# Two-layer graph attention on 8,192 nodes: the mean row as a fixed slot of the list, powers issued inside lists, and four dense pieces of tile 0 placed ahead of layer 1's first list

### What does this kernel compute?

```python
def _L0_gnn_ref(h, adj, W, a):          # layer 1 is the same with h @ W
    Wh = h @ W.T
    a1, a2 = (a[:F_OUT], a[F_OUT:])
    src = Wh @ a1
    dst = Wh @ a2
    e = jax.nn.leaky_relu(src[:, None] + dst[None, :], negative_slope=0.2)
    scores = jnp.where(adj > 0, e, -9e15)
    attention = jax.nn.softmax(scores, axis=1)
    return jax.nn.elu(attention @ Wh)
...
h = jnp.maximum(_layernorm(x, axis=-1), 0.0)      # x: 8192 x 64, adj: 8192 x 8192 int32
x = x + _L0_gnn_ref(h, adj, L0_gnn_W, L0_gnn_a)
h = jnp.maximum(_layernorm(x, axis=-1), 0.0)
x = x + _L1_gnn_ref(h, adj, L1_gnn_W, L1_gnn_a)
```

### Which lines change?

The mean is now summed with a stationary operand of 128 columns, so that it stands on all partitions, and VectorE writes it into slot 0 of the three gather buffers; the list's rows follow from slot 1, and a penalty for slot 0 replaces the list's mean entry. Every job is one slot wider than its list, and some lists are two slots shorter. The store of the mean row goes, the scores row has a semaphore of its own, and layer 1's first gather waits for the table's rows alone. 14 of the 16 matmul groups of layer 1's mean are issued in step 67 instead of 15 in step 73. Three powers are issued inside a later list's gather, and in each step rows are copied ahead of the scores. Four of tile 0's eight pieces of layer 1 go ahead of the first job's scores; the other four follow in the first four jobs, where all eight had followed in the first eight.

```diff
-MEAN_ROW = WIDE
 KEYS = WIDE + 1
+LAST_ROW = WIDE - 1
...
+FRONT = 4
...
-ROOM = (30, 30, 24)
+ROOM = (31, 31, 25)
...
-UNITS = (Unit(1, 3, 30, 2, 11, 14, 16, 16), Unit(4, 4, 26, 2, 15, 18, 20, 20), Unit(8, 4, 22, 2, 18, 21, 23, 23),
+UNITS = (Unit(1, 3, 30, 2, 11, 14, 16, 16), Unit(4, 4, 25, 2, 15, 18, 20, 20), Unit(8, 4, 22, 2, 18, 21, 23, 23),
          Unit(12, 4, 24, 2, 21, 24, 26, 26), Unit(16, 4, 20, 2, 25, 28, 30, 30), Unit(20, 4, 20, 2, 29, 32, 34, 34),
-         Unit(24, 4, 18, 1, 32, 35, 37, 37), Unit(28, 4, 16, 1, 37, 39, 40, 40), Unit(32, 8, 24, 1, 44, 46, 47, 48),
-         Unit(40, 8, 22, 1, 52, 54, 55, 56), Unit(48, 4, 18, 1, 55, 57, 58, 58), Unit(52, 4, 16, 1, 59, 61, 62, 62),
+         Unit(24, 4, 18, 1, 32, 35, 37, 37), Unit(28, 4, 16, 1, 37, 39, 40, 40), Unit(32, 8, 22, 1, 44, 46, 47, 48),
+         Unit(40, 8, 20, 1, 52, 54, 55, 56), Unit(48, 4, 18, 1, 55, 57, 58, 58), Unit(52, 4, 16, 1, 59, 61, 62, 62),
...
-POW_AFTER = {4: (1,), 5: (2,), 6: (3,), 7: (4, 5, 6), 8: (7, 0), 9: (8,), 11: (9,), 12: (10,), 13: (11, 12, 13)}
+POW_IN = {8: (6,), 9: (0,), 10: (8,)}
+POW_AFTER = {4: (1,), 5: (2,), 6: (3,), 7: (4, 5), 8: (7,), 11: (9,), 12: (10,), 13: (11, 12, 13)}
...
-LAYER_1 = ((8, 9, 24, 12), (4, 6, 30, 16), (6, 8, 26, 14), (9, 10, 22, 12), (10, 12, 22, 12), (12, 14, 20, 10),
-           (2, 3, 22, 12), (1, 2, 26, 14), (0, 1, 30, 16), (3, 4, 24, 12))
+LAYER_1 = ((8, 9, 22, 12), (4, 6, 30, 16), (6, 8, 26, 14), (9, 10, 20, 12), (10, 12, 20, 12), (12, 14, 18, 10),
+           (2, 3, 22, 12), (1, 2, 25, 14), (0, 1, 30, 16), (3, 4, 24, 12))
...
-            def store_mean(l):
-                sp.wait_ge(mean_ready, l + 1)
-                sp.dma_start(tabs[l][MEAN_ROW:MEAN_ROW + 1, :], mean_wh[:, :]).then_inc(table_stored, 16)
-                sp.dma_start(scores_row[l].rearrange("(t p) -> t p", p=P), scores_t).then_inc(table_stored, 16)
+            def store_scores(l):
+                sp.wait_ge(scores_copied, l + 1)
+                sp.dma_start(scores_row[l].rearrange("(t p) -> t p", p=P), scores_t).then_inc(scores_stored, 16)
...
-            sp.wait_ge(table_stored, TABLE_1)
+            sp.wait_ge(scores_stored, 32)
...
-                        out=G[b][:, k * ROW:(k + 1) * ROW], out_offset=None, in_=tabs[JOBS[j].layer],
+                        out=G[b][:, (k + 1) * ROW:(k + 2) * ROW], out_offset=None, in_=tabs[JOBS[j].layer],
                         in_offset=bass.IndirectOffsetOnAxis(ap=idx[b][:, k:k + 1], axis=0),
-                        bounds_check=MEAN_ROW, oob_is_err=False).then_inc(gathered[b], 16)
+                        bounds_check=LAST_ROW, oob_is_err=False).then_inc(gathered[b], 16)
...
+                for u in POW_IN.get(j, ()):
+                    power_of(POWERS.index(u))
...
+            for at in range(FRONT):
+                dense_exp(PIECES + at)
+                if at >= 1:
+                    copy_pieces(PIECES + at - 1)
             for j in range(ONES, len(JOBS)):
-                k = j - ONES
+                k, piece = j - ONES, j - ONES + FRONT
                 exp(j)
                 if k >= 1:
                     for i, h, n, t0 in tails_of(j - 1):
                         elu_exp(i, n)
-                if 1 <= k <= PIECES:
-                    copy_pieces(PIECES + k - 1)
-                if k < PIECES:
-                    dense_exp(PIECES + k)
+                if piece <= PIECES:
+                    copy_pieces(PIECES + piece - 1)
+                if piece < PIECES:
+                    dense_exp(PIECES + piece)
...
-                    done = pe.matmul(psA[0:1, 0:G4 * ROW], over_n[:, :], wh[:, cols(q * G4, ROW, G4)],
+                    done = pe.matmul(psA[:, 0:G4 * ROW], over_n[:, :], wh[:, cols(q * G4, ROW, G4)],
...
-                if (t, part) == (TAILS[-2].copied, 0):
+                if (t, part) == (TAILS[-3].copied, 3):
                     pe.wait_ge(dense_taken, PIECES)
                     pe.wait_ge(counted, ONES + 2)
-                    pe.wait_ge(rows_ready, QUADS - 1)
-                    add_means(1, 0, QUADS - 1)
+                    pe.wait_ge(rows_ready, QUADS - 2)
+                    add_means(1, 0, QUADS - 2)
             pe.wait_ge(rows_ready, QUADS)
-            add_means(1, QUADS - 1, QUADS)
+            add_means(1, QUADS - 2, QUADS)
             turn_scores()
             pe.wait_ge(mean_ready, 2)
             turn_lengths(ONES + 2)
+            for at in range(FRONT - 1):
+                turn_dense(PIECES + at)
+                if at >= 1:
+                    dense_products(PIECES + at - 1)
             for j in range(ONES, len(JOBS)):
-                k = j - ONES
-                if 2 <= k <= PIECES + 1:
-                    dense_products(PIECES + k - 2)
-                if 1 <= k <= PIECES:
-                    turn_dense(PIECES + k - 1)
+                piece = j - ONES + FRONT
+                if piece <= PIECES + 1:
+                    dense_products(PIECES + piece - 2)
+                if piece <= PIECES:
+                    turn_dense(PIECES + piece - 1)
...
-            def finish_table(l):
+            def place_mean(l):
+                dve.wait_ge(mean_summed, l + 1)
+                if l == 0:
+                    dve.wait_ge(zeroed, BUFFERS)
+                for b in range(BUFFERS):
+                    done = dve.tensor_reduce(G[b][:, 0:ROW], psA[:, 0:G4 * ROW].rearrange("p (k c) -> p c k", c=ROW), AX.X, ALU.add)
+                done.then_inc(mean_ready, 1)
+
+            def copy_scores(l):
                 dve.wait_ge(scores_turned, l + 1)
                 if l:
-                    dve.wait_ge(table_stored, TABLE_0)
-                dve.tensor_copy(scores_t, psD[0:TILES, 0:P])
-                dve.drain()
-                dve.wait_ge(mean_summed, l + 1)
-                dve.tensor_reduce(mean_wh[:, :], psA[0:1, 0:G4 * ROW].rearrange("p (k c) -> p c k", c=ROW), AX.X, ALU.add)\
-                    .then_inc(mean_ready, 1)
+                    dve.wait_ge(scores_stored, 16)
+                dve.tensor_copy(scores_t, psD[0:TILES, 0:P]).then_inc(scores_copied, 1)
...
-                dve.tensor_scalar(pens[b][:, 0:n * s], z[:, 0:n * s], 1.0, NEG, ALU.add, ALU.mult)
+                penalties = by_tile(pens[b][:, 0:n * (s + 1)], n)
+                dve.tensor_scalar(penalties[:, :, 1:s + 1], by_tile(z[:, 0:n * s], n), 1.0, NEG, ALU.add, ALU.mult)
+                dve.tensor_copy(penalties[:, :, 0:1], no_mean[:, job.first:job.first + n].rearrange("p (c a) -> p c a", a=1))
...
-                dve.scalar_tensor_tensor(key[0][:, 2 * w:2 * w + n], degree[:, 0:n], 0.0, mean_key[:, unit.first:unit.first + n],
-                                         ALU.is_equal, ALU.mult)
-                dve.tensor_scalar(entries[:, 0:n], degree[:, 0:n], 1.0, None, ALU.max)
-                dve.drain()
-                dve.tensor_reduce(length[u % 2][:, :], entries[:, 0:n], AX.X, ALU.add)
+                dve.tensor_scalar(no_mean[:, unit.first:unit.last + 1], degree[:, 0:n], 0.0, NEG, ALU.is_gt, ALU.mult)
+                dve.tensor_reduce(length[u % 2][:, :], degree[:, 0:n], AX.X, ALU.add)
+                dve.drain()
                 top = kept[:, KEPT[u]:KEPT[u] + 8 * -(-unit.slots // 8)]
-                pick(u, top, key[0][:, 0:2 * w + n], key[1][:, 0:2 * w + n], unit.slots)
+                pick(u, top, key[0][:, 0:2 * w], key[1][:, 0:2 * w], unit.slots)
...
+                if t - LAST - 3 in (0, 1):
+                    count(ONES + t - LAST - 3)
                 for i, tail in enumerate(TAILS):
                     if tail.copied == t:
                         copy_rows(i)
+                for u, unit in enumerate(UNITS):
+                    if unit.scored == t:
+                        score(u)
...
+            for at in range(FRONT):
+                dense_piece(PIECES + at)
+                if at >= 2:
+                    dense_take(PIECES + at - 2)
             for j in range(ONES, len(JOBS)):
-                k = j - ONES
+                k, piece = j - ONES, j - ONES + FRONT
                 score(j)
                 if k >= 1:
                     scale_1(j - 1)
@@ -1318,10 +1343,10 @@
                 if j + BUFFERS == len(JOBS):
                     dve.drain()
                     dve.tensor_reduce(over_all[:, :], over[:, :], AX.X, ALU.max).then_inc(over_ready, 1)
-                if k < PIECES:
-                    dense_piece(PIECES + k)
-                if 2 <= k <= PIECES + 1:
-                    dense_take(PIECES + k - 2)
+                if piece < PIECES:
+                    dense_piece(PIECES + piece)
+                if piece <= PIECES + 1:
+                    dense_take(PIECES + piece - 2)
```

More of the change, by code:

```diff
@@ L78, with width @@
     kept: tuple
+    @property
+    def width(self):
+        return self.slots + 1
 @dataclass(frozen=True)
@@ L111 @@
 STAGES = ((1, 0, 23, 25, 28), (2, 0, 26, 28, 31), (3, 0, 29, 31, 34), (4, 0, 33, 35, 38), (5, 0, 37, 39, 41), (6, 0, 40, 42, 44),
```

(73 more changed lines are left out.)

### What does the profiler show before the change?

How to read it: one execution, slowest core, us unless ns; L and a number is a source line. 1 busy time by engine, 2 the same in 40 slices (tenths; PEclk the granted TensorE clock), 3 DMA queues, 4 the chain that set the end, 5 groups by cost and what they waited for, 6 DMA issues and landing times.

```text
span 1147.8 us, 13064 instructions
## 1 busy us (share of the span) xinstructions
PE 769.9 (67%) x3652; PEld 536.8 (47%) x3652; DVE 648.1 (56%) x1889; ACT 566.8 (49%) x422; POOL 545.6 (48%) x503
## 2 busy tenths in 40 slices
PE   3656666867797776586785777646054976668684
PEld 2422223645674454262562455423053855566573
DVE  7341553867676454642555466564175776776735
ACT  5667677867877777877748768500001001110100
POOL 9107646155265330034026324440777777657770
PEclk9995656969797889797889798867577977888797
DMA  9999999999999999999979999510811101111110
GB/s 321 304 245 404 402 404 401 417 402 410 412 404 410 410 406 415 412 350 405 414 305 387 397 415 412 214 17 11 308 19 16 25 15 25 22 23 24 20 22 9
DMA packets 89616, 299.32 MB, mean 261 GB/s; under 512 B 48138, under 2 KB 50342, under 8 KB 57284
## 3 DMA queue, kind: packets, MB, share of 16 engines
q1 hardware_dynamic: 74532, 289.65, 65.8%
q0 software_dynamic: 14368, 8.74, 4.0%
q10 hardware_dynamic: 640, 0.07, 0.1%
HBM read 298.35 MB, written 6.51 MB: 266 GB/s over the span
## 4 chain that ended last, share of the span: by engine, by line
DMA 37%; PE 22%; DVE 11%; issue 9%; ACT 9%; POOL 8%; DVEq 2%; POOLq 1%; SPq 1%; ACTq 0%
DMA arena<-in_adj 36%; PE psS L810 15%; ACT arena L559 8%; POOL G L497 8%; PE psC L747 4%; DVE arena L1097 4%; PE psA L781 1%; PE psW L774 1%; SPq L379 1%; DVE arena L1170 0%; DVE arena L1172 0%; DVE code L967 0%; DVE room L1120 0%; POOLq L516 0%; DVE at_code L969 0%
## 5 line engine op out<-in xcount | busy, mean ns | idle before, releaser
L497 POOL DMA_INDIRECT G<-table,idx x449 | 496.9, 1107 | 367.3 <-issue 236.7
L559 ACT ACTIVATE arena<-arena,minus_half 128x2048 bf16<-128x2048 int32 x252 | 501.4, 1999 | 157.7 <-DMA arena<-in_adj 146.3
L747 PE MATMUL psC<-arena,planes 128*128 128x342 bf16 x1512 | 324.1, 367 | 161.7 <-ACT arena L559 159.6
L810 PE MATMUL psS<-arena,ident 128*128 128x256 f32 (+1 forms) x1440 | 348.2, 405 | 72.0 <-DVE arena L1097 72.0
L810 PEld LDWEIGHTS psS<-arena,ident 128*128 128x128 f32 x1440 | 293.8, 208 | 122.5 <-issue 68.3
L747 PEld LDWEIGHTS psC<-arena,planes 128*128 128x128 bf16 x1512 | 156.2, 112 | 313.2 <-ACT arena L559 168.2
L1097 DVE TENSOR_TENSOR arena<-G,e 128x704 f32<-128x704 f32 (+7 forms) x268 | 209.9, 850 | 42.8 <-PE psS L810 42.8
L967 DVE MAX8 code<-psC 128x8 f32<-128x342 f32 x63 | 32.8, 520 | 262.6 <-PE psC L747 262.6
L578 ACT ACTIVATE e<-e 128x64 f32<-128x64 f32 (+12 forms) x24 | 7.0, 292 | 247.9 <-DVE e L1082 247.9
L525 POOL TENSOR_TENSOR rstd<-var,power 128x4 f32<-128x4 f32 (+1 forms) x14 | 16.7, 1194 | 205.7 <-DVE var L1146 175.9
L800 PE MATMUL psA<-ident,length 128*1 128x128 f32 x48 | 12.8, 365 | 108.6 <-DVE idx L1005 70.3
(11 more groups left out here) (154 smaller groups left out, 574.7 us busy)
## 6 DMA issues: line engine op xcount, KB each, us to landing
arena<-in_adj SPq DMA_DIRECT2D x252, 1024.0 KB, 13.8
G<-table,idx POOLq DMA_INDIRECT x449
acc<-in_adj SPq DMA_DIRECT2D x8, 512.0 KB, 14.9
acc<-scores SPq DMA_DIRECT2D x8, 512.0 KB, 15.9
arena<-in_adj SPq DMA_DIRECT2D x8, 512.0 KB, 11.4
arena<-scores SPq DMA_DIRECT2D x8, 512.0 KB, 12.2
table<-wh SPq DMA_DIRECT2D x4, 528.0 KB
table<-wh SPq DMA_DIRECT2D x16, 132.0 KB
```

Of the source, the lines that this page charges most:

```text
L497: pool.indirect_dma_start(out=G[b][:, k * ROW:(k + 1) * ROW], out_offset=None, in_=tabs[JOBS[j].layer], in_offset=bass.IndirectOffsetOnAxi ...
L559: act.activation(signs[n % SIGNS][:, 0:PART], ring[n % RING].bitcast(I32), ACT.Sign, bias=minus_half[:, :])\
L747: done = pe.matmul(psC[c][:, 0:WIDTH], planes[part * PER_PART + k], signs[n % SIGNS][:, k * WIDTH:(k + 1) * WIDTH], start=(part == 0 and k ...
L810: done = pe.matmul(psS[h][:, 0:n * F], ident[:, :], prod[nth % 2][:, (k - lo) * n * F:(k - lo + 1) * n * F], start=(k == 0), stop=(k == jo ...
```

### What were the times without the change?

| what | value |
|---|---|
| time, median of 3 runs | 1153.02 us (1152.99 to 1153.3) |
| the profiled execution: its time, its span | 1149.62 us, 1147.8 us |
| busy PE, DVE, ACT, POOL | 67%, 56%, 49%, 48% of the span |
| granted TensorE clock, mean | 0.805 |
| indirect gathers (POOL, line 497) | 449, 496.9 us busy, 1107 ns mean |
| chain that ended last | DMA 37%, PE 22%, DVE 11%, issue 9%, ACT 9%, POOL 8% |

### What was expected?

The stream of adj was to set the pace until about 735 us, then layer 1's VectorE and TensorE, then POOL's gathers: 1153.0 - 6 - 2 - 5.5 + 0.5 - 2 = 1138 us, 8 in 10 between 1130 and 1146.

### Faster or slower?

New time over old: 0.9838, so faster.

| what | before | after |
|---|---|---|
| time, median | 1153.16 us (1152.99 to 1154.76) | 1134.07 us (1132.89 to 1138.18) |
| ratio, 95% interval | | 0.9838 (0.9811 to 0.9864) |
| span of the profiled execution | 1147.8 us | 1131.1 us |
| the same pair on a second chip: time | 1154.89 us | 1139.54 us |
| the same pair on a second chip: span | 1154.0 us | 1138.3 us |

A forecast was written before the change was run, and what follows sets the result against it.

The forecast's parts named there:

- The earlier gather: Start of layer 1: first gather 11 us earlier, 5 us given back by mean groups in step 67, net 6 us less.
- The dense pieces: Layer 1's fifth job loses its 4.4 us VectorE piece before POOL's 8.92 us wait ends; 5.5 us less in the sum.
- Shorter lists: Layer 1's first job: one or two gathers fewer, so the second job is scored about 2 us earlier.
- The wider last job: End of layer 1: the last job, now wider, costs 0.5 us more.
- The stream: Until about 735 us, paced by the stream of adj: shorter lists and earlier powers may give about 2 us.
- The order of the two limits: Layer 1: VectorE and TensorE take over the pace; after POOL's wait on the fifth job's products, POOL's gathers set it.
- The strongest way to a slower kernel: Extra slot and row copies waiting for powers ahead of the scores stall the stream over 15 us, 1157 us; slower 0.03.

### Why was the prediction right?

The forecast of 1138 us was borne out: 1134.07 us measured, 1139.54 us on a second chip, and the largest terms are the ones that it named. In layer 1 it had 13.0 us, and from the first score of layer 0's last list to the end the kernel took 363.0 us in place of 376.3, 13.3 us less (13.7 on the second chip). Part of that agreement is luck: a term of 2 us failed, and two others came out 0.5 to 0.9 us larger. Point by point:

The main cause of the gain is in layer 1 and has two parts of like size. With the mean's matmuls put back in front of the last rows and the gather made to wait for the scores row, and all eight dense pieces back in the jobs, the kernel took 1152.73 us, 0.9988 of the kernel before, and from the first score of layer 0's last list to the end it took 376.1 us, like the kernel before (376.3), in place of 363.

The earlier gather. The forecast took 11 us off POOL's wait and gave 5 back, because 14 mean groups now stand ahead of the last list's sum: net 6 us. With the mean's matmuls put back alone, the time from that score to the end grew by 6.8 us, and with the wait for the scores row as well by 6.5. The start of the sum was delayed by 4.5 us as forecast, but the sum then ran in 5.8 us in place of 7.7, so the net cost of the move is 2.7 us. The step that the forecast left out is TensorE's clock: without the groups ahead of it the sum began after 4.64 us of idle time and ran its first 3.7 us at a granted clock of 0.50; behind the groups it ran at 1.00 throughout. Between the end of that sum and the gather 10.2 us went (21.5 to 11.3), near the 11 forecast. Of this, the wait for the scores row was worth nothing that the runs can tell (369.5 us with it, 369.8 without, the mean late in both).

The dense pieces. The forecast held that only the fifth job's piece counts, 4.4 us of VectorE, since it is the last before POOL's wait for products ends and POOL sets the pace from there; a slot's gain or loss per job was to make it 5.5. With no piece in front and the rest of the change kept, the time from the same score to the end grew by 6.4 us: 4.1 us the piece, 1.2 us a longer wait for TensorE inside the same job, 0.9 us behind the last gather. The 1.2 us are again the clock: TensorE was idle for 6.45 us during the piece, where it is idle for 2.20 us in the changed kernel, and the sum behind it ran at 0.50 for about 6 us in place of 3.6. The pieces of jobs six to eight count for nothing: the last 73 gathers, which begin where POOL's last wait for products ends, take 103 us with and without them. That the four pieces in front fit in VectorE's wait for the first list was not quite so: the first score comes 30.8 us after the first gather with them and 28.4 without, but at the second job's score nothing is left of this.

Shorter lists. This is the mis-sized term. One or two gathers fewer were to bring the second job 2 us forward, to the end. Only one gather fewer is issued before the second job's score, and from the first gather to that score it is 64.9 us both before and after. Layer 1 has seven fewer in all (206 against 213), at about 1.4 us each some 10 us of POOL's work. With the two parts above undone, the seven gathers fewer and the mean's extra slot together made the stretch to the last 73 gathers 1.2 us shorter, and nothing of it was left at the end: POOL's waits for weighed jobs came to 21.1 us in place of 13.6. What the seven gathers would give without the extra slot wasn't tried.

The wider last job was to cost 0.5 us; the time behind the last gather is 0.6 us longer (29.1 in place of 28.5).

The stream. 2 us were forecast. In single traces layer 0's last list is scored 2.0 us earlier on one chip and 3.3 us on the other, while three traces from one chip of kernels that are alike up to there scatter by 1.6 us. The medians less layer 1's part leave 5.8 us where the pair was first measured (19.1 less 13.3) and 1.7 us on the second chip (15.4 less 13.7). So some gain is likely, and its size stays open. The reason given for it is only half borne out: with the powers put back behind the lists the kernel took 1139.66 us on another chip, as good as the 1139.54 us with them inside, though such a comparison can miss 3 us. The powers inside bring the ninth list's score forward by 2.9 us and the tenth's not at all. What makes up the gain, the shorter lists of units 8 and 9, the order of copies and scores, or the stores of finished rows, which the change also moves a step later (in a part of it that the diff shown leaves out), wasn't tried and stays open.

The order of the two limits, VectorE with TensorE until the fifth job's products and POOL's gathers behind, was read rightly from POOL's waits. The strongest way to a slower kernel, a stream that stalls for copies of rows, did not occur.

### What carries over to other kernels?

Where two engines set the pace in turn, find the last wait of one for the other: work taken off the first counts only ahead of it, and work taken off the second only behind it. Matmuls that everybody waits for should not be moved to the nearest free place but to one where their successor has its inputs ready late anyway; then a 9 us block cost 2.7. About 4 us of it lay in the successor's wait for its inputs, and 1.9 us came back because the successor no longer found TensorE at the lower clock after idle time. So when work moves on TensorE, ask what runs just before the next sum. And compare traces of different chips by stretches between named events, not by their total: here one kernel's total differed by 5 to 7 us between two chips while layer 1 repeated within half a microsecond.

### What did the runs show of the hardware?

The four pieces in front meet TensorE at the lower of its two clock levels. Windows of the kernel after (stretch, PE, PEld, DVE, ACT, POOL busy, granted clock, DMA share, GB/s):

```profile
800.00:830.00 30.00, 16.69 (x76) 16.00 (x77) 20.66 (x43) 8.46 (x15) 22.99 (x24) 0.50 0.75 269
830.00:860.00 30.00, 24.00 (x108) 20.33 (x107) 18.59 (x28) 2.33 (x4) 24.21 (x20) 0.82 0.08 11
```

The granted clock is 0.50 from 800 to 830 us, which is 1.2 GHz; PE is busy for 16.7 of the 30 us there, and before its first transpose it had done nothing from 799.5 to 807.6. The Trainium skill, "TensorE: Matmul & The Clock Gate", section "Part 1: The HAM clock gate (the "warmup" mystery)", gives 1.2 GHz for the idle state and 2.4 for the busy one; the trace agrees with the two levels, and shows that the four pieces' work ran at the lower one throughout. Four transposes and a piece's 16 products there:

```profile
807.58 1.09 PE L835 MATMUL psD<-ident,arena 128*128 128x128 f32 x4 [8.08 <-ACT arena L596]
...
814.42 3.51 PE L849 MATMUL psA<-wh,pT 128*128 128x64 f32 x16
```

and the same in the kernel before, between jobs, where the granted clock is 1.00 (912 to 915 us):

```profile
912.90 1.89 PE L837 MATMUL psA<-wh,pT 128*128 128x64 f32 x16
...
914.63 0.61 PE L823 MATMUL psD<-ident,arena 128*128 128x128 f32 x4
```

3.51 us against 1.89 for the products, 1.09 against 0.61 for the transposes. VectorE waits 3.53 and 2.15 us for products between the pieces, so that the first score comes 30.8 us after the first gather, and 28.4 without the pieces in front. It costs little: from the first gather to the second job's score it is 64.9 us with them (65.8 on the second chip) and 64.7 without.

The same clock shows in two sums. The sum of layer 0's last list, 26 matmuls, took 7.65 us when it followed 4.64 us of idle time (granted clock 0.50 in its first 3.7 us) and 5.78 us right behind the mean's matmuls (1.00 throughout). And the first 26 matmuls of the fifth job's sum took 8 us when TensorE had been idle for 6.45 us during a dense piece, and 7 us when it had been idle for 2.20 us there; two small matmuls and 2.62 us of idle time stand in front of the sum in both.

A second thing was not expected: the third job takes 40.5 us from its score to the next (899.86 to 940.33) where it took 37.6 (909.93 to 947.51). It became 27 slots wide, and the weighing, which takes at most 13 slots at a time, is now cut in three per half in place of two. Its price wasn't isolated by a run.
